# Masked adapter products: transposes moved from TensorE to VectorE, and the B factors laid out as high and low rows by sample

**Trace summary.** How to read it: one execution, slowest core, us unless ns; L and a number is a source line. 1 busy time by engine, 2 the same in 40 slices (tenths; PEclk the granted TensorE clock), 3 DMA queues, 4 the chain that set the end, 5 groups by cost and what they waited for, 6 DMA issues and landing times.

```text
span 950.0 us, 16509 instructions
## 1 busy us (share of the span) xinstructions
PE 930.3 (98%) x5190; PEld 840.4 (88%) x5190; DVE 512.2 (54%) x837; ACT 343.1 (36%) x581; POOL 0.8 (0%) x7
## 2 busy tenths in 40 slices
PE   7889999999999999999999999999999999999997
PEld 6769889999989999989999989999989999989997
DVE  3845565545655545655545655545655545655543
ACT  4742343333433333433333433333433333433321
POOL 0000000000000000000000000000000000000000
PEclk9799999999999999999999999999999999999999
DMA  8976455556545556545566545566545556545522
GB/s 212 255 141 148 111 134 122 131 133 144 131 121 124 128 135 147 123 125 123 128 133 147 127 121 127 125 135 143 128 123 125 126 134 149 126 119 127 116 63 66
DMA packets 125668, 125.24 MB, mean 132 GB/s; under 512 B 51442, under 2 KB 102132, under 8 KB 123604
## 3 DMA queue, kind: packets, MB, share of 16 engines
q1 hardware_dynamic: 125652, 125.04, 55.7%
HBM read 94.50 MB, written 30.47 MB: 132 GB/s over the span
## 4 chain that ended last, share of the span: by engine, by line
PE 90%; DMA 4%; SPq 3%; DVE 2%; issue 1%; ACT 0%; DVEq 0%; ACTq 0%
PE d_banks L908 28%; PE gu_ps L859 16%; PE gu_ps L856 16%; PE gu_ps L857 16%; PE gu_ps L871 4%; PE gu_ps L873 4%; DMA turned<-blocks 1%; DMA b_raw<-in_b_all 1%; DMA stage<-in_w_down 1%; PE d_banks L927 1%; PE d_banks L929 1%; PE mix_ps L940 1%; PE mix_ps L939 1%; PE mix_ps L941 1%; PE t_bank L836 1%
## 5 line engine op out<-in xcount | busy, mean ns | idle before, releaser
L856 PE MATMUL gu_ps<-wgu_hi,xt_hi 128*128 128x480 f32 x768 | 292.9, 381 | 1.8 <-DVE wgu_lo L622 1.1
L859 PE MATMUL gu_ps<-wgu_hi,xt_lo 128*128 128x480 f32 x768 | 292.7, 381 | 0.0
L857 PE MATMUL gu_ps<-wgu_lo,xt_hi 128*128 128x480 f32 x768 | 292.2, 380 | 0.0
L856 PEld LDWEIGHTS gu_ps<-wgu_hi,xt_hi 128*128 128x128 f32 x768 | 144.9, 189 | 24.8 <-DVE wgu_lo L622 2.2
L859 PEld LDWEIGHTS gu_ps<-wgu_hi,xt_lo 128*128 128x128 f32 x768 | 144.7, 188 | 22.8
L857 PEld LDWEIGHTS gu_ps<-wgu_lo,xt_hi 128*128 128x128 f32 x768 | 144.9, 189 | 22.4
L908 PE MATMUL d_banks<-wd_hi,at_hi 128*128 128x256 f32 (+2 forms) x704 | 155.0, 301 | 0.6 <-DVE wd_lo L622 0.6
L441 ACT ACTIVATE at_hi<-stage 128x512 fp32r<-128x512 f32 (+1 forms) x92 | 54.8, 596 | 274.1 <-DMA stage<-turned 274.1
L908 PE MATMUL d_banks<-wd_lo,at_hi 128*128 128x256 f32 (+2 forms) x704 | 152.4, 297 | 0.0
L908 PE MATMUL d_banks<-wd_hi,at_lo 128*128 128x256 f32 (+2 forms) x704 | 152.0, 297 | 0.0
L908 PEld LDWEIGHTS d_banks<-wd_hi,at_hi 128*128 128x128 f32 (+1 forms) x704 | 121.5, 190 | 5.2 <-DVE wd_lo L622 0.8
(11 more groups left out here) (65 smaller groups left out, 628.6 us busy)
## 6 DMA issues: line engine op xcount, KB each, us to landing
b_raw<-in_b_all SPq DMA_DIRECT2D x128, 204.0 KB, 5.8
a_raw<-in_a_all SPq DMA_DIRECT2D x128, 152.0 KB, 2.4
turned<-blocks SPq DMA_DIRECT2D x61, 256.0 KB, 2.4
stage<-turned SPq DMA_DIRECT2D x244, 64.0 KB, 1.9
xt_raw<-in_x_cols SPq DMA_DIRECT2D x32, 256.0 KB, 6.6
xr<-in_x_rows SPq DMA_DIRECT2D x32, 256.0 KB, 3.5
out<-xr SPq DMA_DIRECT2D x32, 256.0 KB, 6.8
turned<-blocks SPq DMA_DIRECT2D x31, 192.0 KB, 2.4
```

The lines of the kernel that those rows point to most:

```text
L856: nc.tensor.matmul(ps, xt_hi[:, p, c, :], w_hi, start=(c == 0), stop=False)
L857: nc.tensor.matmul(ps, xt_hi[:, p, c, :], w_lo, start=False, stop=False)
L859: last = nc.tensor.matmul(ps, xt_lo[:, p, c, :], w_hi, start=False, stop=(j == 0 and c == HC - 1))
```

**Starting point.**

| | before |
|---|---|
| median of 3 runs | 950.66 us (949.8 to 951.74) |
| the profiled execution | 951.87 us, span 950.0 us |
| PE busy | 930.3 us, 98% |
| DVE busy | 512.2 us, 54% |
| ACT busy | 343.1 us, 36% |
| DMA | 125.24 MB, 132 GB/s over the span, queue busy 55.7% |
| chain that ended last | PE 90%, DMA 4%, SyncE's queue 3%, DVE 2% |

**Reference program.**

```python
def lora_add(base, inp, A, B):                 # A, B: the factors of each sample's adapter
    t = einsum('bri,bni->bnr', A[idx], inp)
    return base + einsum('bor,bnr->bno', B[idx], t) * 0.5
gate = lora_add(einsum('bnh,fh->bnf', x, W_gate), x, A_gate, B_gate)    # f = 1376, h = 512
up   = lora_add(einsum('bnh,fh->bnf', x, W_up),   x, A_up,   B_up)
act  = silu(gate) * up
x = x + lora_add(einsum('bnf,hf->bnh', act, W_down), act, A_down, B_down)
x = x + einsum('bct,bcd->bdt', x, w_mix[idx2])                          # a 32 x 32 matrix per sample
```

**Modification.** VectorE masks into a layout of (sample, high or low, rank), in which the non-zero parts lie in 32 x 32 blocks on the diagonal. It then transposes the 128 x 256 (`t_turn`) and 128 x 128 (`td_turn`) results with its own transpose of 32 x 32 blocks, from `t_own` into `tt_raw` and from `td_own` into `tdt_raw`; the three TensorE transposes of a step and their PSUM bank go. So that the B factors fit this layout, each sample's 16 rows are stored twice in DRAM and come as 32 partitions; ScalarE rounds all 128 partitions of `b_gu` and `b_dn`, and VectorE rewrites them in place (`split_rows`): times `of_lo` (1 for rows of the low part, 0 for the high) minus what stands there, the sign being undone by `own`. `b_raw` now has one tile in all 128 partitions (gate and up only), and its next load waits for `b_done` of the tile before; the down factor comes in transfers of its own into two buffers (`b_dn_mem` and a piece of `stage`). `blocks` moves into `stage`.

```diff
-        b_raw = sb("b_raw", [P, BROW])
+        b_raw = sb("b_raw", [P, 2 * F])
+        b_dn_mem = sb("b_dn_mem", [P, H])
...
+        b_dn_raw = (b_dn_mem, stage[:, 1, :])
+        blocks = stage[:, 0, :].rearrange("p (k c j) -> p k c j", k=QUADS, j=Q)
...
             def load_b(tile, which, first=False):
+                if not first:
+                    sp.wait_ge(b_done, tile.times(NS))
+                for s in range(SAMPLES):
+                    sp.dma_start(b_raw[2 * RANK * s:2 * RANK * (s + 1), :],
+                                 b_all[bass.ds(which[s], 1), :, 0:2 * F].rearrange("a r n -> (a r) n")
+                                 ).then_inc(b_ld, 16)
+
+            def load_b_down(tile, which, first=False):
                 if not first:
                     sp.wait_ge(bd_done, tile.times(1, -1))
                 for s in range(SAMPLES):
-                    at = SR * tile.parity + RANK * s
-                    sp.dma_start(b_raw[at:at + RANK, :],
-                                 b_all[bass.ds(which[s], 1)].rearrange("a r n -> (a r) n")
-                                 ).then_inc(b_ld[tile.parity], 16)
+                    sp.dma_start(b_dn_raw[tile.parity][2 * RANK * s:2 * RANK * (s + 1), :],
+                                 b_all[bass.ds(which[s], 1), :, 2 * F:].rearrange("a r n -> (a r) n")
+                                 ).then_inc(bd_ld[tile.parity], 16)
...
             load_b(t0, of_t0, first=True)
+            load_b_down(t0, of_t0, first=True)
...
-            load_b(t0 + 1, of_t1, first=True)
+            load_b(t0 + 1, of_t1)
...
                 if more:
                     load_b(i + 2, which)
+                    load_b_down(i + 2, which)
                 store(i - 1)
...
             def t_t(tile):
-                act.wait_ge(tt_mm, tile.times(1, 1))
-                hi(tt_hi[:], tt_ps).then_inc(tt_hi_done, 1)
+                act.wait_ge(tt_turned, tile.times(1, 1))
+                act.wait_ge(up_mm, tile.times(NS))
+                hi(tt_hi[:], tt_raw[:]).then_inc(tt_hi_done, 1)
...
+            def split_rows(dst, src):
+                return nc.vector.scalar_tensor_tensor(dst, src, of_lo[:, 0:1], dst.bitcast(F32), ALU.mult,
+                                                      ALU.subtract)
+
             def b_slice(tile, j):
-                half, other = b_half(tile)
                 dve.wait_ge(b_hi_done, tile.times(NS, j + 1))
-                lo(b_gu[other, :, gu_cols(j)],
-                   b_raw[half, 0:2 * F].rearrange("p (g f) -> p g f", g=2)[:, :, gu_cols(j)],
-                   b_gu[half, :, gu_cols(j)]).then_inc(b_done, 1)
+                split_rows(b_gu[:, :, gu_cols(j)], b_raw_cols(j)).then_inc(b_done, 1)
...
+            def t_turn(tile, first=False):
+                dve.wait_ge(t_done, tile.times(1, 1))
+                if not first:
+                    dve.wait_ge(tt_done, tile.times(1))
+                nc.vector.transpose(tt_raw[:].rearrange("p g n -> p (g n)"),
+                                    t_own[:].rearrange("p g s d r -> p (g s d r)")).then_inc(tt_turned, 1)
...
+            def td_turn(tile, first=False):
+                dve.wait_ge(td_done, tile.times(1, 1))
+                if not first:
+                    dve.wait_ge(tdt_done, tile.times(1))
+                nc.vector.transpose(tdt_raw[:], flat(td_own[:])).then_inc(tdt_turned, 1)
...
                 mix(i - 1)
                 t_mask(i)
+                t_turn(i)
...
                 td_mask(i - 1, first=second)
+                td_turn(i - 1, first=second)
...
                 dense(i, 1, 0, head=head)
-                t_transpose(i, first=head)
...
                 dense(i, 1, 1, head=head)
-                if prev:
-                    td_transpose(i - 1)
...
+    b_all = np.concatenate([b_all, b_all], axis=1)
```

More of the change, by code:

```diff
@@ L74, in build @@
     ROWS = P // SAMPLES
-    RANK = b_all.shape[1]
+    RANK = b_all.shape[1] // 2
     SR = SAMPLES * RANK
@@ L127, in build @@
         act_sb = sb("act_sb", [P, FC * P])
-        blocks = sb("blocks", [P, QUADS, BATCH, Q])
         at_hi = sb("at_hi", [P, 2, BATCH, P], F32R)
         at_lo = sb("at_lo", [P, 2, BATCH, P], F32R)
-        t_own = sb("t_own", [P, 2, 2, SR])
+        t_own = sb("t_own", [P, 2, SAMPLES, 2, RANK])
+        tt_raw = sb("tt_raw", [P, 2, P])
         tt_hi = sb("tt_hi", [P, 2, P], F32R)
         tt_lo = sb("tt_lo", [P, 2, P], F32R)
-        td_own = sb("td_own", [P, 2, SR])
+        td_own = sb("td_own", [P, SAMPLES, 2, RANK])
+        tdt_raw = sb("tdt_raw", [P, P])
         tdt_hi = sb("tdt_hi", [P, P], F32R)
         tdt_lo = sb("tdt_lo", [P, P], F32R)
-        own = sb("own", [P, SR])
+        own = sb("own", [P, SAMPLES, 2, RANK])
+        of_lo = sb("of_lo", [P, 1])
         ident = sb("ident", [P, P])
@@ L146, in build @@
         tr_ps = bank("tr_ps")
-        t_bank = bank("t_bank")
-        tt_ps = t_bank[:, 0:2 * P].rearrange("p (g n) -> p g n", g=2)
-        tdt_ps = t_bank[:, 2 * P:3 * P]
         idx_ld = sem("idx_ld")
@@ L154, in build @@
         a_ld = [sem(f"a_ld{n}") for n in range(2)]
-        b_ld = [sem(f"b_ld{n}") for n in range(2)]
+        b_ld = sem("b_ld")
+        bd_ld = [sem(f"bd_ld{n}") for n in range(2)]
         mix_ld = sem("mix_ld")
@@ L161, in build @@
         own_zero = sem("own_zero")
+        lo_set = sem("lo_set")
         own_set = sem("own_set")
@@ L191, in build @@
         t_done = sem("t_done")
-        tt_mm = sem("tt_mm")
+        tt_turned = sem("tt_turned")
         tt_hi_done = sem("tt_hi_done")
@@ L195, in build @@
         td_done = sem("td_done")
-        tdt_mm = sem("tdt_mm")
+        tdt_turned = sem("tdt_turned")
         tdt_hi_done = sem("tdt_hi_done")
@@ L238, in piece_of, with both, flat, b_raw_cols @@
             return (j * 2 + g) * HC + c
-        def b_half(tile):
-            return (slice(0, SR), slice(SR, P)) if tile.parity == 0 else (slice(SR, P), slice(0, SR))
+        def both(ap):
+            return ap.rearrange("p (s r) -> p s r", s=SAMPLES).unsqueeze(2).to_broadcast([P, SAMPLES, 2, RANK])
+        def flat(ap):
+            return ap.rearrange("p s d r -> p (s d r)")
+        def b_raw_cols(j):
+            return b_raw[:].rearrange("p (g f) -> p g f", g=2)[:, :, gu_cols(j)]
         def by_chunk(ap, n):
@@ L256, in moved_to @@
             return tile.of_parity(MOVED * 3, MOVED * (nth[b] - before))
-        def twice(ap):
-            return ap.unsqueeze(1).to_broadcast([P, 2, SR])
         def gu_cols(j):
@@ L394, in _ @@
             load_b(t0 + 2, of_t2)
+            load_b_down(t0 + 1, of_t1, first=True)
+            load_b_down(t0 + 2, of_t2)
             def step(i, more=True, head=False, tail=False):
@@ L465, in b_slice @@
             def b_slice(tile, j, first=False):
-                half, _ = b_half(tile)
-                act.wait_ge(b_ld[tile.parity], tile.of_parity(16 * SAMPLES))
+                act.wait_ge(b_ld, tile.times(16 * SAMPLES, 16 * SAMPLES))
                 if not first:
                     act.wait_ge(up_mm, tile.times(NS, j + 1 - NS))
-                hi(b_gu[half, :, gu_cols(j)],
-                   b_raw[half, 0:2 * F].rearrange("p (g f) -> p g f", g=2)[:, :, gu_cols(j)]
-                   ).then_inc(b_hi_done, 1)
+                hi(b_gu[:, :, gu_cols(j)], b_raw_cols(j)).then_inc(b_hi_done, 1)
             def b_down(tile, first=False):
-                half, _ = b_half(tile)
-                act.wait_ge(b_ld[tile.parity], tile.of_parity(16 * SAMPLES))
+                act.wait_ge(bd_ld[tile.parity], tile.of_parity(16 * SAMPLES))
                 if not first:
                     act.wait_ge(d_mm, tile.times(1))
-                hi(b_dn[half, :], b_raw[half, BD0:]).then_inc(bd_hi_done, 1)
+                hi(b_dn[:], b_dn_raw[tile.parity][:]).then_inc(bd_hi_done, 1)
             def mix(tile, first=False):
@@ L520, in t_t @@
             def t_t(tile):
-                act.wait_ge(tt_mm, tile.times(1, 1))
-                hi(tt_hi[:], tt_ps).then_inc(tt_hi_done, 1)
+                act.wait_ge(tt_turned, tile.times(1, 1))
+                act.wait_ge(up_mm, tile.times(NS))
+                hi(tt_hi[:], tt_raw[:]).then_inc(tt_hi_done, 1)
             def td_t(tile, first=False):
-                act.wait_ge(tdt_mm, tile.times(1, 1))
+                act.wait_ge(tdt_turned, tile.times(1, 1))
                 if not first:
                     act.wait_ge(d_mm, tile.times(1))
-                hi(tdt_hi[:], tdt_ps).then_inc(tdt_hi_done, 1)
+                hi(tdt_hi[:], tdt_raw[:]).then_inc(tdt_hi_done, 1)
             def h_part(tile, first=False):
@@ L604, in _ @@
             act.wait_ge(consts, 1)
-            nc.scalar.activation(t_own[0:1, 0, 0, 0:1], ident[0:1, 0:1], ACT.Silu)
+            nc.scalar.activation(t_own[0:1, 0, 0, 0, 0:1], ident[0:1, 0:1], ACT.Silu)
             t0 = Tile(0, 0)
@@ L640, in a_down @@
                 lo(a_down_to(wd_lo), a_down_from(tile), a_down_to(wd_hi)).then_inc(ad_done, 1)
```

(41 more changed lines are left out.)

**Outcome.** Change in run time: +3.2%.

| | before | after |
|---|---|---|
| median | 950.23 us (4 runs, 948.89 to 951.74) | 980.71 us (4 runs, 978.42 to 983.4) |
| ratio | | 1.0316, 95% interval 1.0297 to 1.0336 |
| profiled span | 950.0 us | 976.6 us |
| PE busy | 930.3 us, 98% | 928.0 us, 95% |
| DVE busy | 512.2 us | 525.7 us |

The account below looks back on a forecast made before the run. The prediction took TensorE to bound the middle of the kernel. From 950.7 us it took 11 for three transposes off TensorE and added 5.5 for longer B loads at the start: 945.2 us predicted, range 939 to 953.

Parts of the forecast that it names:

- In the middle of the kernel TensorE is the bound: Middle of the kernel: TensorE is busy in every one of a step's 28.5 us, each waiting only for the one before.
- The bytes: In the loop: B transfers double from 0.82 to 1.67 MB a tile, end near 467, and just fit before ScalarE at 468.13.
- The start: Start of the kernel: longer B loads, on the chain and ahead of the weights, cost some 5.5 us at 217 to 255 GB/s.
- The transposes: Each loop step: three transposes leave TensorE, saving 0.35 us a step, 11 us over 31 steps.
- VectorE: Each loop step: VectorE's two new transposes take 0.4 and 0.25 us, splits of B cost the same; off the path.
- The rival that was named: In the loop: larger B transfers land after 468, delay ScalarE and activations; TensorE waits 0.5 us a step, 956 us; slower 0.15.

**Why the prediction was wrong.**

The forecast was 945.2 us (939 to 953), faster; 980.7 us was measured.

- **The main cause: SyncE's list of work became the bound of every step, through four more transfers issued, not through their bytes.** Bringing the down factor separately costs SyncE's queue 2.0 us a step, and in the loop it had about 0.9 us to spare (23.7 us of waiting for VectorE in 27 waits; none is left after the change). The kernel before with its B transfers merely cut in two, the same bytes in eight issues instead of four, took 979.4 us (ratio 1.0293, 1.0268 to 1.0319). The changed kernel with the four down transfers issued by GpSimd instead took 943.4 us (0.9913, 0.9885 to 0.9941). The step went from 28.53 to 29.41 us, times 30 steps the 26.6 us of the two profiled spans. TensorE shows it as 29.8 us of waiting for `tdt_lo`, the low part of the down adapter's transposed `t`. It stands in VectorE's order behind a block transpose that waits for a late transfer to DRAM.

- **The step of the prediction that failed: "In the middle of the kernel TensorE is the bound", taken as leave to count only what TensorE loses.** TensorE was the bound, but by a hair: in the middle step that the prediction read, SyncE issued the first `put` (the activations on their way to DRAM) at 468.54, right after VectorE's transpose ended, and had waited only 0.9 us for it. The prediction counted the bytes of the doubled B load; the four new issues it put at nothing, without a reason. It had read their price in the trace of the kernel before: four B issues take 1.85 us. The Trainium skill, in "DMA: Bandwidth & Descriptors", section "Issuing engines are not separate DMA queues", says that issuing from several engines only saves the sequencer's time to initiate the transfers, which is usually small beside the transfer. This case's traces agree that the transfers themselves were not made cheaper: with GpSimd as issuer of the down factor they took 60.0% of the 16 DMA engines over 943.7 us, without it 58.3% over 976.6 us, about 566 and 569 us. And one issue, 0.5 us, is small beside a landing of 6.0 us. But here four of them a step, taken from SyncE, were worth 37 us.

- **The bytes: right that they fit, and in the loop they cost nothing.** Each of a tile's B transfers for gate and up grew from 204 to 344 KB (the former with the down part in it), and the median landing went from 5.8 to 6.0 us. ScalarE never waited for B in the loop. With half the rows in each B transfer, and so the bytes of before, the changed kernel took 980.4 us, the same as with all. A tile's B bytes went from 0.84 to 1.67 MB; the prediction had 0.82 for the first.

- **The start: over-priced.** 5.5 us were put down for the longer B loads; by its own figures, 1.44 MB at 217 to 255 GB/s, it would have been 5.6 to 6.6. The first mixing matmul came 0.8 us later. The first B load stayed on the chain with 9.75 us, where it had 10.18 before, with 1.7 times the bytes in it. With half the rows in each transfer it took 9.39 us. The term assumed a fixed total rate of the queues, but the rate between 14 and 24 us rose from 212 GB/s before to 268 after; why it rose no run shows.

- **The transposes: nearly right.** 0.35 us a step were predicted for the three that leave TensorE. With SyncE relieved by one transfer in place of four for the down factor (it brings the rows of fixed adapters), the step is 28.21 us, 0.31 us less than before, and the kernel took 942.2 us (0.9913, 0.9889 to 0.9937). The saving was there; SyncE's list hid it.

- **VectorE: right that it is off the path, its sizes a little low.** The two new transposes take 0.45 and 0.31 us (0.4 and 0.25 were estimated). The 0.67 us that they were scaled from is the mean of two shapes; the 128x512 transpose alone takes 0.71 us. The split of B for gate and up takes 1.17 us in the mean against 1.11. With this work in place the kernel ran at 942 to 943 us once SyncE had fewer issues, so it isn't on the path.

- **The rival that was named had nearly the right place and the wrong mechanism.** It had TensorE wait 0.5 us a step, 956 us in all, because the larger transfers land late. (Its 956 doesn't come out of its own terms: 0.5 us in each of 31 steps on top of 945.2 would be 960.7 us.) TensorE did come to wait behind the activations' way through DRAM, but because a busy issuer started that way late. It cost 1.2 us a step: the step grew by 0.9 us, and the 0.3 us that the transposes would have given were lost.

**What to carry to other kernels.**

Before a transfer is split or one is added, add up the issuing engine's own list for one step: issues (about 0.5 us each here), register reads, and waits for its own transfers. Then compare the sum with the step, and look whether that engine still waits for anyone; here "waits for VectorE 0.9 us a step" was about its whole reserve. Count such waits in the loop alone, as those at the end of the kernel make the reserve look larger. If the reserve is smaller than the new issues, merge transfers or give some to an idle engine.

**What the runs showed of the hardware.**

- In this loop, bound by SyncE's list, the number of issues and not the bytes set the price of the B loads: 26.7 MB more in the same number of transfers cost nothing that can be measured (980.4 against 980.7 us). The share of the 16 DMA engines went from 54.5% to 58.3% for 21% more bytes.
- One issue of SyncE costs 0.50 us on its queue (four in 2.0 us, 474.07 to 476.08). Reading four indices into registers costs 2.8 to 3.0 us, as much as six issues, and it happens twice in a step: about 5.8 of 29.4 us.
- TensorE's transposes of 128x128, recorded with 0.27 us each, were worth about 0.10 us each: 0.31 us a step for three.
- Transfers issued by GpSimd (128 of 64 KB) ran beside VectorE's work without measurable harm: 943.4 us against 942.2 us with the same bytes issued by SyncE in one transfer a tile.
